# Two message tables instead of four, with the third and fourth scatter of a group ordered behind the first and second

**Profile.** One profiled execution on the slowest core, in us unless ns is written; L12 is line 12 of the kernel. 1 busy time (PEld: TensorE's weight loads), 2 busy tenths in 40 slices (PEclk: granted clock), 3 DMA queues, 4 the chain that ended last, 5 costly groups with the idle time before them and its releaser, 6 DMA issues.

```text
span 5063.0 us, 74034 instructions
## 1 busy us (share of the span) xinstructions
PE 2012.9 (40%) x17579; PEld 1510.9 (30%) x17579; DVE 2839.0 (56%) x10563; ACT 976.2 (19%) x2534; POOL 2215.7 (44%) x2364
## 2 busy tenths in 40 slices
PE   3741122222025545455454343234446663234440
PEld 3631122222013333333332222123345552223320
DVE  2248888888863333333333799633447774334578
ACT  0114433333531111111111222100003331000021
POOL 0014444443027777777777000366660004666500
PEclk9999999999999999999999776555555555555575
DMA  7655444443673333333333434111110001111113
GB/s 173 183 135 141 134 130 128 124 114 98 43 57 52 49 50 51 49 52 49 51 50 46 134 129 154 31 25 26 26 24 31 35 35 32 26 26 26 20 21 55
DMA packets 504948, 356.44 MB, mean 70 GB/s; under 512 B 352637, under 2 KB 405875, under 8 KB 504890
## 3 DMA queue, kind: packets, MB, share of 16 engines
q1 hardware_dynamic: 398266, 284.39, 22.3%
q0 software_dynamic: 106624, 71.38, 11.0%
HBM read 227.44 MB, written 128.12 MB: 70 GB/s over the span
## 4 chain that ended last, share of the span: by engine, by line
DVE 29%; POOL 26%; issue 25%; ACT 6%; DMA 6%; PE 3%; DVEq 2%; POOLq 2%; SPq 2%; ACTq 0%
POOL A L576 13%; POOL agg L654 12%; DMA ACC<-in_node_type_dram 3%; DVE ACC L1530 2%; DVE ACC L1533 2%; DVE A L1520 2%; DVE A L1617 2%; DMA A<-tab,idx 1%; DVE A L1626 1%; DVE A L1423 1%; DVE A L1623 1%; DVE X L1634 1%; POOL idx L571 1%; DVE A L1634 1%; PE psum L993 1%
## 5 line engine op out<-in xcount | busy, mean ns | idle before, releaser
L576 POOL DMA_INDIRECT A<-tab,idx x1568 | 1514.2, 966 | 688.4 <-issue 370.6
L571 POOL COPY idx<-gsrc 128x4 int32 (+1 forms) x294 | 59.9, 204 | 1518.5 <-DMA tab<-A 844.1
L654 POOL DMA_INDIRECT agg<-ACC,idxs x392 | 619.8, 1581 | 123.4 <-issue 118.8
L1107 PE MATMUL psum<-A,oneh 128*128 128x48 bf16 x6960 | 430.5, 213 | 368.9 <-DMA A<-tab,idx 326.3
L1816 DVE TENSOR_TENSOR ACC<-ACC,psum 128x98 f32 (+5 forms) x784 | 238.6, 304 | 589.0 <-PE psum L1107 504.6
L1107 PEld LDWEIGHTS psum<-A,oneh 128*128 128x128 bf16 x6960 | 343.8, 114 | 411.9 <-issue 233.1
L1060 PE MATMUL psum<-ACC 128*128 128x50 f32 x784 | 190.8, 421 | 564.5 <-DVEq L1731 564.5
L1060 PEld LDWEIGHTS psum<-ACC 128*128 128x128 f32 x784 | 174.5, 328 | 730.1 <-DVEq L1731 726.8
L1018 PE MATMUL psum<-A,oneh 128*128 128x49 bf16 x3480 | 162.8, 218 | 544.1 <-DVE A L1525 544.1
L1104 PE MATMUL psum<-oneb,oneh 128*128 128x1 bf16 x1160 | 179.1, 174 | 379.4 <-DMA A<-tab,idx 283.6
L1721 DVE TENSOR_TENSOR ACC<-cols,A 128x4 f32<-128x4 f32 x98 | 16.2, 165 | 553.2 <-DMA A<-tab,idx 553.2
(11 more groups left out here) (248 smaller groups left out, 4611.4 us busy)
## 6 DMA issues: line engine op xcount, KB each, us to landing
A<-rows SPq DMA_DIRECT2D x294, 256.0 KB, 3.7
agg<-A SPq DMA_DIRECT2D x196, 200.0 KB
ACC<-agg SPq DMA_DIRECT2D x112, 350.0 KB, 5.4
A<-tab,idx POOLq DMA_INDIRECT x1568, 2.5
ACC<-in_node_type_dram SPq DMA_DIRECT2D x48, 476.0 KB
tab<-ACC SPq DMA_DIRECT2D x49, 320.0 KB, 4.3
tab<-A SPq DMA_DIRECT2D x28, 504.0 KB, 3.1
tab<-A SPq DMA_DIRECT2D x49, 288.0 KB, 2.1
```

The source lines that it names most:

```text
L576: pool.indirect_dma_start(to(g * Q + k), None, table[:, :], bass.IndirectOffsetOnAxis(ap=idx[:, g, k:k + 1], axis=0)).then_inc(s_ga[g * Q ...
L654: pool.indirect_dma_start(aggs[k][:, :], bass.IndirectOffsetOnAxis(ap=idxs[:, g, k:k + 1], axis=0), osum[g][:, k, :], None, compute_op=ALU ...
L1107: mm = pe.matmul(psum[:, 2 * g + k // 2, at:at + H], oneh[:, g * Q + k, tile[w]], gatb[:, g * Q + k, b, :], start=b == 0, stop=b == PARTS - 1)
```

**Timings so far.**

| what | value |
|---|---|
| time, median of 3 (lowest to highest) | 5063.69 us (5058.01 to 5065.23) |
| span of the profiled execution | 5063.0 us |
| busy, whole span: PE, PEld, DVE, ACT, POOL | 2012.9, 1510.9, 2839.0, 976.2, 2215.7 us |
| first layer's edge loop, 330 to 1150 us: DVE busy, POOL busy, DMA share | 675.97 us, 362.37 us, 0.46 |
| second layer's edge loop, 1490 to 2798 us: POOL busy, PE busy, DMA share | 1014.19 us, 650.35 us, 0.36 |
| second layer's node stage, 2798 to 3190 us: DVE busy, PE busy, granted PE clock | 360.57 us, 164.04 us, 0.70 |
| scatters (L654): count, busy, idle before them | 392, 619.8 us, 123.4 us |
| matmuls that add the tables up (L1088): count, busy | 448, 164.0 us |

**Task.**

```python
gate = silu(edge_attr @ W1.T + b1) @ W2.T + b2
gate = gate + sum(emb[z[src]] * (emb[z[dst]] @ adaptW.T), axis=-1, keepdims=True)
cw   = where(distances < CUTOFF, 0.5 * (cos(pi * distances / CUTOFF) + 1.0), 0.0)
msg  = gate * h[dst] * (cw * node_mult[dst])[:, None]
agg  = segment_sum(msg, src, N)              # 48 columns
tot  = segment_sum(node_mult[dst], src, N)   # one column
agg  = agg / clip(tot, 1e-8)[:, None]
x    = layernorm(h + agg) * gamma + beta
x    = layernorm(x_in + x)                   # outer residual
```

**Modification.** The number of tables falls from four to two. Tiles 0 and 2 of a group go into table 0, tiles 1 and 3 into table 1. The third scatter now waits until the first has landed, the fourth until the second has. With the constant, the zero fills, the loads of the node stage and the matmuls that add the tables up fall to half their number.

```diff
-TABLES = 4
+TABLES = 2
...
                     if k == Q // 2:
                         pool.wait_ge(s_oc, n * 2 + 2)
                         tick(it)
-                    pool.indirect_dma_start(aggs[k][:, :], bass.IndirectOffsetOnAxis(ap=idxs[:, g, k:k + 1], axis=0),
+                    if k >= TABLES:
+                        pool.wait_ge(s_sc[g * Q + k - TABLES], it * 16 + 16)
+                        tick(it)
+                    pool.indirect_dma_start(aggs[k % TABLES][:, :], bass.IndirectOffsetOnAxis(ap=idxs[:, g, k:k + 1], axis=0),
                                             osum[g][:, k, :], None, compute_op=ALU.add).then_inc(s_sc[g * Q + k], 16)
...
             def sum1(q):
                 for s in range(2):
-                    pe.wait_ge(s_ld[s], q * 64 + 64)
+                    pe.wait_ge(s_ld[s], q * (16 * TABLES) + 16 * TABLES)
```

**Predicted.** The prediction took GpSimd to limit the second layer's edge loop: 5063.7 us + 31 for the two waits - 8 at the node stage's opening - 1 for clearing gave about 5086 us, range 5064 to 5116.

**Effect.** Slower: a run takes 1.6% more time than it did.

The changed kernel takes 5144.51 us (median of 4, 5140.05 to 5148.92) where the kernel before, run beside it, takes 5062.29 us (5058.01 to 5065.23). The ratio is 1.0164, 95% interval 1.015 to 1.0179: slower by 82 us, where 5086 us, 22 more than before, was forecast. The profiled execution has a span of 5147.2 us against 5063.0, 84.2 us more.

What follows compares the result with a forecast made beforehand.

Steps and rivals of the forecast that it cites:

- 3.3 us as the prediction had it: Second layer's edge loop: every scatter was taken to land about 3.3 us after its start.
- GpSimd bounds the edge loop: Second layer's edge loop, 98 groups: GpSimd issues transfers one after another, 0.30 us between them; added waits cost 31 us.
- a released scatter starts 0.77 us behind the landing: Edge loop: a scatter waiting for an earlier one starts 0.77 us after that one lands, as read at the loop's end.
- The strongest way to the other side: Edge loop: released scatters start at the landing, 3.3 us, before 3.82 us; waits free, 5055 us; chance of faster 0.10.
- the third scatter comes 0.27 us late: Each edge-loop group: waiting for the first, the third scatter starts at 4.07 to 4.1 us instead of 3.82.
- the fourth adds only 0.05 us: Each edge-loop group: the fourth's release falls about when the third ends, adding 0.05 us, for 0.32 us a group.
- halving the tables saves about 8 us at the opening of the node stage: Node stage's opening: half the matmuls' 12.52 us is 6.3 us, perhaps 8 with fewer loads; first-layer clearing 1 us at most.

**Why the prediction was wrong.**

**The main cause.** The changed kernel is 82 us slower mainly because the fourth scatter of a group waits for the second one to land, and a second scatter lands 3.85 us after its start, not 3.3 us as the prediction had it. Its transfer runs beside SyncE's loads for a coming group. The third scatter's wait for the first makes the smaller part, 0.19 us of a group's 0.97. Over 98 groups the fourth scatter starts 6.65 us after the first instead of 5.68, which is 97 us in the edge loop, and GpSimd is the engine that sets that loop's time. With the two waits put into the kernel of before, four tables kept, the time rose by 89 us; with the third scatter's wait alone by 20 us. With SyncE's loads held back behind the second scatter's landing the changed kernel was only 24 us slower than before.

**That GpSimd bounds the edge loop, so that every delay between its scatters is paid in full: right.** The gaps grew by 0.97 us a group (6.65 - 5.68), 95 us over 98 groups, and the loop by 96.6 us.

**That a released scatter starts 0.77 us behind the landing: right.** It had been read from a single wait at the loop's end. In the changed kernel the third scatter, and the fourth too, starts 0.79 us (median) after the scatter that it waits for has landed. The strongest way to the other side, that a released scatter starts at once and both waits are free, fell with that.

The Trainium skill (Perfetto Trace Analysis, "DMA Instruction — SWDGE (GPSIMD)") says that the profiler's end of such a transfer is the end of descriptor generation, not of the data movement. The trace agrees: a scatter is shown with 1.58 us (median) and lands 3.2 to 3.85 us after its start. Its length in the timeline was rightly not used as the time after which a wait on it is free.

**That the third scatter comes 0.27 us late: nearly right.** It comes 0.19 us late (4.00 instead of 3.81), since a first scatter lands at 3.22 us, not 3.3.

**That the fourth adds only 0.05 us, since it waits for the second in the same rhythm: this is the step that failed.** The prediction took one landing time for all scatters, from VectorE's start behind a group's *last* scatter (3.37 us) and from one landing at the end of the loop (3.16 us). Both belong to the fast kind; the 3.37 us hold 0.2 us between the landing and VectorE's start besides, for a last scatter lands at 3.17 us in the mean. Second and third scatters landed at 3.78 and 3.76 us already in the kernel before, where nothing waited for them and so no wait in the profile named them. With 3.85 us the fourth scatter should start 1.92 + 3.85 + 0.79 = 6.56 us after the first, the median measured; some second scatters land late, up to 4.98 us after their start, and the mean is 6.65. The fourth scatter's term was 0.05 us and measured 0.78 (0.97 - 0.19). The 0.73 us too little are 72 us over 98 groups. The third scatter's term, 0.08 us too large (8 us), and the 5 us by which the profiled kernel came to the loop earlier went the other way, which leaves about the 58 us of the miss.

**Why a second scatter lands late: SyncE's loads.** Before the change they are issued from 2.6 us (median) after a group's first scatter starts, and in the 3.5 us that hold them in one group the DMA engines are 0.71 busy at 131 GB/s, where in the 3.5 us ahead of that they are 0.22 busy at 19 GB/s. With the loads held back the second scatter landed at 3.18 us, the third at 3.24, and the fourth, now beside the loads, at 4.03. The kernel of before with the loads held back did not gain (5055.09 against 5055.77 us), so that it is the wait that makes the landing cost time.

The Trainium skill (DMA: Bandwidth & Descriptors, "Queues, rings and completion order") says that each of the DMA engines goes round between the queues that have work for it, a whole packet at a time. That agrees with a landing that moves from 3.18 to 3.85 us as another queue's loads come in; that packets are the reason was not tried. The trace's records of the DMA engines' work bear on it: a second scatter's 144 records, 9 for each engine, take 0.05 us each beside the loads and 0.06 us each with the loads held back (kernel of before), so that in the mean none is slower. But their first one starts 2.34 instead of 2.16 us after the scatter, their last one ends at 3.11 instead of 2.84 us, and the landing follows 0.61 instead of 0.34 us behind that (medians). The added time lies ahead of, between and behind these pieces of work, not in them.

**That halving the tables saves about 8 us at the opening of the node stage and at most 1 us elsewhere: right in size.** The opening, from the last scatter's landing to the end of the first matmuls, fell from 19.4 to 11.7 us. With all of the savings and no wait the kernel was 6.3 us faster (interval 3 to 13 us). Elsewhere the tables' loads and matmuls are hidden: VectorE waits for their sums twice in the stage, and fewer zero fills show no gain.

**The range ended 28 us too low.** The error of 0.5 us in one landing was taken 98 times. The spread of that one quantity over the scatters of a group, 3.17 to 3.78 us, would have put the fourth scatter at 6.5 us, and the forecast near 5134 us (5063.7 + 98 x 0.8 - 8).

**What stays open.** The second scatter landed 0.07 us later in the changed kernel than with the same waits and four tables (3.85 against 3.78), 7 us of loop time. Whether that is the shared table or the chip was not separated. Part of it is probably the chip, for second scatters that nothing waited for landed at 3.78 us in the kernel before, on the chip that ran it beside the changed one, and at 3.74 and 3.75 us in two kernels with four tables on the chip of the experiments; that leaves some 3 or 4 us for the table, by an estimate. The profiled changed kernel also reached the edge loop 5 us earlier than the profiled kernel before. In other runs that start does not go with the number of tables (1479.0 us with four tables and with two, both with the waits), and no cause was found.

**What to carry to other kernels.**

Before a wait is put on a transfer, read the landing of just that transfer, in its place in the loop, not a line's median: here 3.3 us for the line hid 3.2 and 3.8. Lay its start and landing beside what the other queues move at that moment, for a landing that nobody waited for costs nothing until somebody does. Where an ordering wait can't be avoided, move the bulk loads of other queues out of the window between the transfer and its waiter; here that took back 58 of the 82 us (24 us slower instead of 82).

**What the runs showed of the hardware.**

Not expected: a scatter of 128 rows of 50 floats takes 0.6 to 1.1 us longer to land when 400 KB of loads from another queue pass through the DMA engines at the same time (3.18 against 3.78 us for the second, 3.17 against 4.25 us for the fourth in the kernel of before with the loads moved). Its time on GpSimd doesn't change by that: 1575 ns in the median with the loads in either place, to 1 ns. And of accumulating two scatters of a group into one table, ordered by a wait, no more than 0.07 us of landing time was seen (3.85 against 3.78 us with four tables), and part of that can be the chip.
